# A selective state space layer with experts on eight cores: own states weighed by GpSimd and summed in token form, C rows loaded by DMA

### What is the reference?

```python
# x: (2, 2048, 256); D = 256 channels, 16 states, 4 taps
xc = silu(causal_depthwise_conv(layernorm(x), conv_w) + conv_b)
delta = softplus(xc @ Wd.T + bd)
Bm, Cm = xc @ Wb.T, xc @ Wc.T
A = -exp(log_a)
def step(h, t):
    h = exp(A * delta_t) * h + delta_t * xc_t * B_t      # per channel and state n
    return h, einsum('bdn,bn->bd', h, C_t)               # y: states weighed by C and summed over n
y = scan(step, 0)
x = x + (y * sigmoid(layernorm(x) @ Wg.T + bg)) @ Wo.T + bo
# then layernorm, sigmoid router with top 2 of 8 experts (256 -> 352 -> 256, squared relu, bf16),
# plus a shared expert in f32, and the residual
```

### What does the change do?

GpSimd weighs states 0 to 12 and VectorE only 13 to 15. For the 13 states TensorE sums by transposing matmuls that accumulate in PSUM with the tokens on the partitions; after the last of them ScalarE copies the sum to SBUF in two halves and TensorE turns it back into the banks in which states 13 to 15 are summed. TensorE makes 14 of the 16 own inputs (8 before), GpSimd 2; 13 of the own diagonals come from ScalarE (5 before). All 16 rows of C come by broadcast loads into a ring of 8 rows, so the split of C into three bf16 parts and its broadcast by matmuls are gone. The state ring has 4 places. The third pair of PSUM banks serves inputs up to own unit 11. In the front, VectorE copies the turned u of chunk 0 before its convolution of chunk 2, and TensorE runs 7 filler matmuls before the convolution of chunk 1. The weights of the tail are loaded in two parts.

```diff
-POOL_C_MAX = 8
-H_RING, P_RING = 3, 3
-
-
-PE_INPUT = {'near': (3, 4, 6, 9, 10, 13, 14), 'far': (0, 5, 7, 9, 10, 12, 13, 15), 'own': (1, 2, 4, 5, 7, 10, 11, 14)}
+C_RING = 8
+H_RING, P_RING = 4, 3
+
+
+PE_INPUT = {'near': (3, 4, 6, 9, 10, 13, 14), 'far': (0, 5, 7, 9, 10, 12, 13, 15), 'own': (2, 3, 4, 5, 6, 7, 8, 9, 10, 11, 12, 13, 14, 15)}
 DVE_INPUT = {'near': (0, 5, 11, 15), 'far': (3,), 'own': ()}
-DIAG_ACT = {'near': (4, 6), 'far': (0,), 'own': (2, 5, 7, 11, 14)}
+DIAG_ACT = {'near': (4, 6), 'far': (0,), 'own': (3, 4, 5, 6, 7, 8, 9, 10, 11, 12, 13, 14, 15)}
 ACT_AHEAD = 1
-POOL_C = (0, 1, 4, 6, 8, 10, 11, 13)
+POOL_C = (0, 1, 2, 3, 4, 5, 6, 7, 8, 9, 10, 11, 12)
 DIAG_AHEAD = 2
-C_AHEAD, SUM_LAG, WEIGH_LAG, POOL_LAG = 0, 3, 1, 3
+SUM_LAG, WEIGH_LAG, POOL_LAG = 3, 1, 1
 
 START_FILL, OWN_FILL, UNIT_FILL = 18, 8, 0
-LAST_FILL = (0, 0, 0)
-CHAIN_FILL = {"gated": 0, "xn2": 0}
+JOB_FILL = {('conv', 1, 1): 7}
+INPUT_FILL = {}
...
-        1: [("conv", 2, 0), ("ut", 0, 0)],
-        2: [("stats", 4, 0)],
+        0: [("stats", 0, 0), ("shift", 0, 0), ("norm", 0, 1), ("stats", 1, 0), ("bias", 0, 0), ("shift", 1, 0),
+            ("norm", 1, 0), ("stats", 2, 0), ("head", 1, 0), ("shift", 2, 0), ("conv", 0, 0), ("norm", 1, 1),
+            ("stats", 3, 0), ("delta", 0, 0), ("shift", 3, 0), ("R", 0, 0), ("delta", 0, 1), ("br", 0, 0), ("R", 0, 1),
+            ("conv", 1, 0)],
+        1: [("ut", 0, 0)],
+        2: [("stats", 4, 0), ("conv", 2, 0)],
...
+    "sp": {
+        0: [("store", 0)],
+        6: [("store", 1), ("tail", 0), ("tail", 1), ("store", 2)],
+        14: [("store", 3)],
+        15: [("c", 0), ("c", 1), ("c", 2), ("c", 3), ("c", 4), ("c", 5), ("c", 6), ("c", 7), ("c", 8), ("c", 9), ("c", 10),
+            ("c", 11), ("c", 12), ("c", 13), ("c", 14), ("c", 15)],
...
+        def state(n):
+            return spl[:] if n % H_RING == H_RING - 1 else hb[:, n % H_RING]
+
         def weighed(n):
             return pb_more[:] if n % P_RING == 2 else pb[:, n % P_RING]
 
-        def c_row(i):
-
+        def c_row(n):
+
+            i = n % C_RING
             return in_xc[:, i] if i < OWN * DH else more_c[:, i - OWN * DH]
+
+        def c_there(eng, n):
+            eng.wait_ge(c_loaded[n % C_RING], 16 * (n // C_RING + 1))
...
-            return q % 3 if q < FIRST_OWN else q % 2
+            return q % 3 if q < FIRST_OWN + LAST_WIDE else q % 2
...
-        wk = banks[:, 0:4]
+        y_tokens = work.rearrange("p i (k d) -> p (i k) d", d=D)
+        y_states = banks[:, 2:4].rearrange("p j (h t) -> p j h t", h=DH)
         near_sums = work[:, 0, 0:DH * N].rearrange("p (h n) -> p h n", h=DH)
-        yacc = work.rearrange("p j (h t) -> p j h t", h=DH)
-        turned = yacc
+        turned = work.rearrange("p j (h t) -> p j h t", h=DH)
...
-            def load_c(i):
-                n = POOL_C[i]
+            def load_c(n):
                 sp.wait_ge(bc_stored[OWN], 16)
-                if i < OWN * DH:
-                    sp.wait_ge(u_made[i // DH], DH)
-                sp.dma_start(c_row(i), bc_own[N + n:N + n + 1, :].partition_broadcast(P)).then_inc(c_loaded[i], 16)
+                if n < OWN * DH:
+                    sp.wait_ge(u_made[n // DH], DH)
+                if n >= C_RING:
+                    sp.wait_ge(*weighted(n - C_RING))
+                sp.dma_start(c_row(n), bc_own[N + n:N + n + 1, :].partition_broadcast(P)).then_inc(c_loaded[n % C_RING], 16)
...
+                part = slice(0, t0) if i == 0 else slice(t0, w_tail.shape[1])
+                sp.dma_start(wt[:, part], w_tail[:, part]).then_inc(tail_loaded, 16)
...
-            def split_c(i):
-
-                pool.wait_ge(c_part, 1 + 2 * i)
-                if i == 0:
-                    g.tensor_tensor(c_rem, bcT[:, OWN % 2], c_parts[0:2 * N], ALU.subtract).then_inc(c_rest, 1)
-                else:
-                    pool.wait_ge(c_rest, 1)
-                    g.tensor_tensor(c_rem, c_rem, c_mid, ALU.subtract).then_inc(c_rest, 1)
...
-            def split_c(i):
-
-                if i == 0:
-                    act.wait_ge(delta_made.sem, delta_made.after(OWN))
-                    act.wait_ge(br_copied[OWN], 1)
-                    s.copy(c_parts[0:2 * N], bcT[:, OWN % 2]).then_inc(c_part, 1)
-                elif i == 1:
-                    act.wait_ge(c_rest, 1)
-                    s.copy(c_mid, c_rem).then_inc(c_part, 1)
-                    s.copy(c_parts[2 * N:2 * 2 * N], c_rem).then_inc(c_part, 1)
-                else:
-                    act.wait_ge(c_rest, 2)
-                    s.copy(c_parts[2 * 2 * N:], c_rem).then_inc(c_part, 1)
...
+            for j in range(2):
+                act.wait_ge(y_summed, POOL_C[-1] + 1)
+                s.copy(y_copy[:, 2 * j:2 * j + 2, :], y_tokens[:, 2 * j:2 * j + 2, :]).then_inc(y_copied, 1)
...
-                dve.wait_ge(c_made, n + 1 - sum(k <= n for k in POOL_C))
+                c_there(dve, n)
                 if n >= P_RING:
                     dve.wait_ge(y_summed, n - P_RING + 1)
                 if part.stop == CH:
                     dve.wait_ge(used, FIRST_OWN + n + 1)
                 else:
                     dve.wait_ge(half_scanned, n - (N - HALVED) + 1)
-                c = [k for k in range(N) if k not in POOL_C].index(n)
-                v.tensor_tensor(weighed(n)[:, :, part], hb[:, n % H_RING, :, part],
-                                wk[:, 2 + c % 2, part].unsqueeze(1).broadcast_to([P, DH, part.stop - part.start]),
+                v.tensor_tensor(weighed(n)[:, :, part], state(n)[:, :, part],
+                                c_row(n)[:, part].unsqueeze(1).broadcast_to([P, DH, part.stop - part.start]),
                                 ALU.mult).then_inc(weighted_v, 1)
...
+            def warm(*job):
+
+                if job in JOB_FILL:
+                    fill(banks[:, place(*job)[0]], JOB_FILL[job])
...
             def convolve(c, h):
 
                 place_free(pe, "conv", c, h)
+                warm("conv", c, h)
...
                 part, n, h = units[q]
                 d = diag_groups.index((part, n))
                 a, b = span(part)
+                slot_free(pe, q)
+                if q in INPUT_FILL:
+                    fill(sum_in_psum(q)[:, 0:CH], INPUT_FILL[q])
                 pe.wait_ge(*diag_of((part, n)))
                 for c in chunks(part):
                     pe.wait_ge(ut_copied[c], 1)
-                slot_free(pe, q)
                 col = 0
                 for i in ((h,) if part == "far" else range(DH)):
                     for k in range((b - a) // P):
...
-            def broadcast_c(n):
-                if n in POOL_C:
-                    return
-                c = [k for k in range(N) if k not in POOL_C].index(n)
-                if c == 0:
-                    pe.wait_ge(sel_c_made, 3)
-                    pe.wait_ge(c_part, 4)
-                    pe.wait_ge(ut_copied[OWN], 1)
-                    pe.wait_ge(br_copied[OWN], 1)
-                    pe.wait_ge(used, FIRST_OWN)
-                if c >= 2:
-                    pe.wait_ge(weighted_v, c - 1)
-                t.matmul(wk[:, 2 + c % 2, :], sel_c[:, N + n:N + n + 1].broadcast_to([3 * 2 * N, P]), c_parts, start=True, stop=True).then_inc(c_made, 1)
+            opened = set()
+
+            def opens(bank):
+
+                first = bank not in opened
+                opened.add(bank)
+                return first
 
             def sum_state(n, halves=(0, 1)):
 
                     if j not in halves:
                         continue
                     pe.wait_ge(made, count + HALVED * j)
+                    if n in POOL_C:
+                        if n == POOL_C[0]:
+                            pe.wait_ge(first_made, 1)
+                        for k in range(KT):
+                            for h in range(DH):
+                                last = t.matmul(y_tokens[:, k, h * P:(h + 1) * P], weighed(n)[:, h, k * P:(k + 1) * P], ident[:], is_transpose=True,
+                                                start=(n == POOL_C[0] and k % 2 == 0 and h == 0), stop=False, skip_group_check=True)
+                    else:
+                        for h in range(DH):
+                            for i in range(part.start * 2 // CH, part.stop * 2 // CH):
+                                last = t.matmul(y_states[:, i, h], ident[:], weighed(n)[:, h, i * CH // 2:(i + 1) * CH // 2],
+                                                start=opens(i), stop=False, skip_group_check=True)
+                    last.then_inc(y_summed, 1)
+
+            def turn_states(j):
+
+                pe.wait_ge(y_copied, j + 1)
+                for k in (2 * j, 2 * j + 1):
                     for h in range(DH):
-                        for i in range(part.start * 2 // CH, part.stop * 2 // CH):
-                            last = t.matmul(yacc[:, i, h], ident[:], weighed(n)[:, h, i * CH // 2:(i + 1) * CH // 2],
```

(102 more changed lines are left out.)

11 lines of the change are left out of this document (removed).

### What did one profiled run look like?

One profiled execution on the slowest core, in us unless ns is written; L12 is line 12 of the kernel. 1 busy time (PEld: TensorE's weight loads), 2 busy tenths in 40 slices (PEclk: granted clock), 3 DMA queues, 4 the chain that ended last, 5 costly groups with the idle time before them and its releaser, 6 DMA issues.

```text
span 225.0 us, 3418 instructions; the slowest of 8 cores (219.8 to 225.0 us)
## 1 busy us (share of the span) xinstructions
PE 198.3 (88%) x1101; PEld 141.5 (63%) x1101; DVE 185.6 (82%) x360; ACT 155.8 (69%) x252; POOL 118.7 (53%) x76
## 2 busy tenths in 40 slices
PE   8879491898799799899979989998999869999994
PEld 3433231484475584377779867987968648976673
DVE  2795599879898999979888799999999864368884
ACT  2648859198996789999998798646482034398870
POOL 1121708564794079599999999396998000000000
PEclk9999969599999999999999999999999999999999
DMA  6954050889779322522214087301000000000002
GB/s 158 283 101 76 12 140 1 122 109 159 126 135 251 98 106 93 173 91 81 93 49 139 26 220 225 96 0 47 0 0 4 0 0 0 3 0 1 0 3 93
DMA packets 8865, 18.64 MB, mean 83 GB/s; under 512 B 1168, under 2 KB 3728, under 8 KB 8720
## 3 DMA queue, kind: packets, MB, share of 16 engines
q1 hardware_dynamic: 6976, 14.73, 23.5%
q0 software_dynamic: 1152, 3.15, 9.5%
q10 hardware_dynamic: 720, 0.55, 1.0%
HBM read 20.78 MB, written 0.79 MB: 96 GB/s over the span
## 4 chain that ended last, share of the span: by engine, by line
PE 57%; DVE 19%; ACT 9%; issue 8%; POOL 3%; DMA 2%; DVEq 0%; ACTq 0%; POOLq 0%
PE banks L1463 18%; PE banks L1393 7%; PE banks L1500 6%; PE banks L1600 5%; PE banks L1613 4%; DVE xin L1169 4%; PE banks L1383 3%; ACT banks L891 3%; DVE u_own L1012 3%; PE banks L1590 2%; PE banks L1583 2%; DMA xin<-x 2%; DVE ring L1151 2%; PE banks L1546 2%; PE banks L1402 2%
## 5 line engine op out<-in xcount | busy, mean ns | idle before, releaser
L1463 PEld LDWEIGHTS banks<-diag,uT 128*128 128x128 f32 x496 | 58.6, 195 | 9.0 <-issue 8.7
L1463 PE MATMUL banks<-diag,uT 128*128 128x128 f32 x496 | 60.2, 279 | 3.1 <-DVE xin L1169 1.5
L1154 DVE SCALAR_TENSOR_TENSOR ring<-banks,ring 128x1024 f32<-128x1024 f32 x32 | 37.8, 1222 | 5.9 <-PE banks L1463 1.9
L678 POOL TENSOR_TENSOR ring<-u,Bb 128x1024 f32<-128x1024 f32 x14 | 32.9, 2380 | 9.6 <-DMA Bb<-bc_far 7.0
L1500 PE MATMUL banks<-xn,ident 128*128 128x256 f32 x88 | 21.2, 384 | 2.2 <-DVE xn L1184 1.5
L1151 DVE SCALAR_TENSOR_TENSOR ring<-banks,ring 128x512 f32<-128x512 f32 x32 | 20.5, 682 | 0.9 <-PE banks L1463 0.7
L645 POOL TENSOR_TENSOR u<-delta,xc 128x512 f32<-128x512 f32 x6 | 10.1, 1696 | 19.9 <-DVE delta L1027 19.9
L895 ACT ACTIVATE banks<-delta_own,negA 128x512 f32<-128x512 f32 x16 | 10.4, 682 | 14.7 <-DVE xin L1169 14.7
L1500 PEld LDWEIGHTS banks<-xn,ident 128*128 128x128 f32 x88 | 16.3, 190 | 6.1 <-POOL xn L690 2.0
L631 POOL TENSOR_SCALAR_AFFINE_SELECT diag<-BT 128x512 f32<-128x512 f32 (+1 forms) x15 | 15.7, 1048 | 7.7 <-ACT BT L805 7.7
L681 POOL TENSOR_TENSOR ring<-u_own,Bb 128x1024 f32<-128x1024 f32 x8 | 18.8, 2360 | 0.0
(11 more groups left out here) (162 smaller groups left out, 368.4 us busy)
## 6 DMA issues: line engine op xcount, KB each, us to landing
Bb<-bc_far SPq DMA_DIRECT2D x8, 512.0 KB, 3.8
wuT<-w_up POOLq DMA_DIRECT2D x4, 384.0 KB, 8.4
wdT<-w_down POOLq DMA_DIRECT2D x4, 384.0 KB, 10.2
Bb<-bc_near SPq DMA_DIRECT2D x3, 512.0 KB, 9.4
xc<-bc_own SPq DMA_DIRECT2D x6, 256.0 KB, 4.8
xpT<-w_tail SPq DMA_DIRECT2D x1, 1032.0 KB, 7.1
xin<-x SPq DMA_DIRECT2D x2, 512.0 KB, 8.6
Bb<-bc_own SPq DMA_DIRECT2D x4, 256.0 KB, 3.8
```

Of the source, the lines that this page charges most:

```text
L678: g.tensor_tensor(sum_in_sbuf(q), u[:, h, a:b], row, ALU.mult).then_inc(input_pool, 1)
L1154: last = v.scalar_tensor_tensor(out=drop, in0=keep, scalar=1.0, in1=drop, op0=ALU.mult, op1=ALU.mult, accum_out=acc[:, 1, h, n:n + 1])
L1463: last = t.matmul(sum_in_psum(q)[:, col:col + P], uT[:, a // P + k, i * P:(i + 1) * P], diag[:, d % DIAGS, k * P:(k + 1) * P], start=True, ...
```

### How long did it take before?

| | before |
|---|---|
| time, median of 3 runs | 229.01 us (228.44 to 229.57) |
| time of the profiled execution | 226.49 us |
| span of its slowest core | 225.0 us |

### What was predicted before the run?

VectorE and TensorE were taken to bound the own units before the change, TensorE alone after it. Front -1.5, GpSimd and ScalarE relief -1.2, own units +0.5 gave -2.2 us: 226.8 us, range 223.0 to 230.0.

### Did it help?

Change in run time: -3.2%.

The kernel with the change takes 221.22 us (220.15 to 222.72, 4 runs) against 228.72 us before (228.27 to 229.57, 4 runs): ratio 0.968, 95% interval 0.961 to 0.976, or 7.5 us less. The profiled execution after took 220.15 us, its slowest core (core 0) 218.4 us. The forecast was 226.8 us, with 223.0 to 230.0 as its range.

A forecast was written before the change was run, and what follows sets the result against it.

The forecast's parts named there:

- the front: Ahead of the own units: copy of u goes first and fillers keep TensorE busy; counted as 1.5 us gained.
- the own units: 132 to 178 us: five weighings leave VectorE, TensorE gets more work and alone sets the pace; put at +0.5 us.
- all three terms of the sum: Front -1.5 us, relief of GpSimd and ScalarE -1.2 us, own units +0.5 us: together -2.2 us.
- The step that failed there: In the front: TensorE's 4.53 us wait for the copy of u shrinks, VectorE waits somewhat for its next input instead; 1.5 us.
- the low clock: In the front: TensorE's convolution before the awaited copy ran 5.37 us at granted clock 0.84 to 0.85; fillers keep TensorE busy.
- The mechanism: In the own units: TensorE alone sets the pace, about 2.9 us a unit against a scan of 2.45.
- 2.9 us for an input and a token-form sum: In an own unit: TensorE's cost, from 1.97 us an input and an estimated 1.0 us a token-form sum.
- TensorE's load: In the own units: +2.7 us, six inputs adding 11.8 us, cheaper sums saving 9.1; broadcasts and turning back cancel.
- The relief of GpSimd and ScalarE at the end of the far units: GpSimd, busy all 14 us there, loses a 1.15 us step; ScalarE, full 90 to 118 us, loses small casts: 1.2 us together.

### Why was the prediction wrong: the front was undersized by a factor of three, the own units had the wrong sign?

The kernel went from 228.72 to 221.22 us, 7.5 us less, where I had forecast 2.2 us less (226.8 us, range 223.0 to 230.0). Faster was the right direction; all three terms of the sum were off.

**The main cause is the front, and in it the order on VectorE.** With the two changes to the front undone (the 7 filler matmuls and the order "copy of the turned u first, then the convolution of chunk 2") and all else of the change kept, the kernel took 226.05 us: the front is worth 4.8 of the 7.5 us, where the prediction had 1.5 us. With the old order alone put back it took 226.64 us (5.4 us more), with the fillers alone removed 223.3 us (2.1 us more).

**The step that failed there** took the copy's delay as a wait of TensorE (4.53 us) and set against it that VectorE would wait instead. It took that convolution on VectorE (on the slowest core the line "34.38 4.55 DVE L1012 ... x3") only as work to be moved. It is not 4.55 us of work: the same three instructions take 2.33 us when GpSimd does not multiply beside them. On three of the eight cores before the change (the late ones, among them the slowest) the convolution of chunk 2 (all operands in SBUF) ran beside GpSimd's multiplication of u by B; on the core that set the time three of its steps took 4.55 us, on one of the five quick cores 2.77 us. Kept apart by one wait on GpSimd, with the old order otherwise as it was, the four steps took 2.9 us on the slowest core and the kernel 223.9 us instead of 226.64: 2.7 us gained by making an engine wait. The new order has this effect without the wait: while GpSimd multiplies, VectorE copies u out of PSUM (1.22 us, as it takes when GpSimd does not multiply) and goes on with other steps; the convolution comes after, in 3.0 us. The remaining 2.7 us of what the old order costs stand with what the prediction did see, the late copy and the low clock behind it (TensorE still waited 4.01 us and ran its next four matmuls in 3.78 us instead of 1.98); how much each of these costs stays open.

The Trainium skill, page "SBUF — State Buffer", section "Who interferes with whom", says that a VectorE instruction with two SBUF inputs contends with a GpSimd instruction that reads SBUF, and that the pair of ports they share is an exclusive lock: whichever comes second blocks in full. The traces agree: a step with two SBUF tensors, 0.75 us alone, that began 0.61 us into a GpSimd multiplication was shown as 2.72 us long and ended 0.55 us after that multiplication. A first step of VectorE's convolution, which reads one tensor and takes 0.55 us alone, was lengthened as well, to 2.17 us when it began 0.46 us into a multiplication.

**Why the slowest core gains more than the others.** The metric is the slowest of eight cores. Before, five cores began the prefix sum of chunk 1 at 47.0 to 47.6 us and three at 49.3 to 50.8 us; after, all eight began it at 46.3 to 47.4 us. With the front undone four cores still had spans of 216.3 to 218.8 us, as good as those of the changed kernel (216.0 to 218.4), but the other four had 221.6 to 224.3 us. The change hardly speeds a core of the quick pattern; it takes the late pattern away. Which pattern a core of the old order gets goes with TensorE's convolution of chunk 1: on the 24 cores of the three kernels with the old order and no fillers (the kernel before, the same with one more matmul in each own unit, and the changed kernel with the front undone) it took 6.34 to 6.69 us on all 11 quick cores and 3.67 to 5.37 us on all 13 late ones, because GpSimd's multiplications come behind it and VectorE's convolution does not. With the fillers and the old order it took 3.67 us on all eight cores, and all eight were late. The prediction read one core, the slowest, and priced its pattern as if it were the cost of the program.

**The clock carries it further.** On the late cores before the change TensorE waited 4.53 us for the copy (7.82 us on one), and its next four matmuls took 3.78 us, nearly twice the 1.98 us at full clock (2.4 GHz; the low level is 1.2 GHz); the granted clock between 42 and 52 us was 0.79. The delta behind them came later too. The prediction named the low clock, rightly, but took only the convolution of chunk 1 for it. That convolution took 5.37 us before on the slowest core, 3.67 us after with fillers, and 6.70 us on the slowest core without them; in the new order its speed is worth 2.1 us. Yet alone the fillers were worth nothing: with the old order the kernel took 226.64 us with them and 226.05 us without, since an earlier convolution only sent GpSimd earlier into VectorE's.

**The own units gave 2.3 us where +0.5 us was forecast.** On every core the time from the first own scan to the first gate fell from 45.93 to 43.63 us. The mechanism was right: TensorE sets the pace after the change. One more filler matmul of 0.22 us in each unit lengthened this stretch by 2.4 us after the change and by 0.5 us before it. The size was wrong. I had taken 2.9 us for an input and a token-form sum from the lengths of merged rows (1.97 us for 16 weight loads, 1.0 us for the sum). But the next row begins before such a row ends. From start to start an input takes 1.78 us and a sum 0.88 us, 2.66 us a unit. After the change TensorE's inputs follow each other at this pace from 133.93 to 163.19 us, 11 units, over which the 0.24 us make 2.6 of the 2.8 us of error. Counted the same way, TensorE's load did not grow by 2.7 us: six inputs more (6 x 1.78 = 10.7), thirteen sums at 0.88 instead of 1.73 (11.1 less), eight broadcasts less (about 0.2 each) and the turning back (0.9) come to about 1 us less.

**The relief of GpSimd and ScalarE at the end of the far units gave nothing, where 1.2 us was forecast.** GpSimd did reach the own u earlier in its queue: 6.8 us from the start of the input two ahead of it (112.16 to 118.92 us), against 7.9 us before (116.07 to 123.95 us). But TensorE turns that u behind 64 input matmuls, 7.4 us without a gap, which ended at 120.7 us, after GpSimd's 120.19 us. It was so before the change too: GpSimd had that u at 125.21 us, and TensorE turned it at 125.48 us, after a wait that the profile puts down to a copy by ScalarE. A busy share of 14.00 in 14 us said that GpSimd was full, not that the next step waited for it. From the prefix sum's last part to the first own scan the quickest cores took 55.9 us before and 55.8 us after.

The terms as measured: front 4.8 us, own units 2.3 us, tail 0.2 us; 0.2 us is not assigned. The intervals of the ratios are 1 to 2.6% wide, and by ratios instead of medians the front is worth 5.4 us, so the sum against 7.5 us is good to 1 or 2 us; the own units' 2.3 us is exact to 0.02 us on all cores of the traces.

### What carries over to other kernels?

Look at every core, not only the slowest: where some cores run the same program 4 us faster, find the first instruction whose duration differs, and see what runs beside a long VectorE instruction on GpSimd, for a blocked VectorE instruction is shown as busy and long, not as idle. Expect that speeding up the engine ahead of two others can bring them into collision: here the cores with the quicker TensorE convolution were the late ones. Reordering so that VectorE works from PSUM while GpSimd works in SBUF was worth more here than the work removed. Take the cost of a stream on TensorE from start to start of successive groups, not from the length of a merged row, and price a relief only where a wait names the relieved engine.

### What did the runs show of the hardware that was not expected?

- Steps of a VectorE convolution in SBUF (128x512 f32) took 2.9 us for four undisturbed and 6.5 us beside GpSimd multiplications in SBUF. The prefix sums show the same: 1.28 us on one core before the change, and 3.44 us on another, where a GpSimd multiplication started at the same time. After the change this collision is still there on all eight cores (2.9 us), and no run removed it. It works the other way as well: a multiplication that began while a VectorE step was running took 2.78 us instead of 2.35.

```profile
50.77 3.44 DVE L1039 TENSOR_TENSOR_SCAN R<-one,R,delta 128x512 f32<-128x512 f32 x1
50.78 2.35 POOL L681 TENSOR_TENSOR ring<-u,Bb 128x1024 f32<-128x1024 f32 x1 [0.66 <-issue]
```

- An accumulating f32 transpose of 128x128 takes 0.88 / 8 = 0.11 us, the same as a plain f32 matmul of that size (1.78 / 16 = 0.11 us); a plain one with 256 columns takes 1.73 / 8 = 0.22 us (before the change, 144.85 us to the 146.58 us of the line below). So the token form halves the cost of a sum as it halves the columns of each matmul; that it transposes makes no difference to be seen.

```profile
146.58 1.70 PEld L1500 LDWEIGHTS banks<-xn,ident 128*128 128x128 f32 x8
```

- Seven filler matmuls were followed by a convolution of eight matmuls at full clock, 3.67 us on every core; without them it took 5.1 to 6.7 us on 30 cores of 32 and 3.67 us on two. In the old order this still gave no time, as it led into the collision.
